# Two small-head attentions: operand format, row halves of the array and the width of a maximum

**Trace summary.** One profiled execution on the slowest core, in us unless ns is written; L12 is line 12 of the kernel. 1 busy time (PEld: TensorE's weight loads), 2 busy tenths in 40 slices (PEclk: granted clock), 3 DMA queues, 4 the chain that ended last, 5 costly groups with the idle time before them and its releaser, 6 DMA issues. The chain is left out here.

```text
span 5504.0 us, 71751 instructions
## 1 busy us (share of the span) xinstructions
PE 5013.3 (91%) x23742; PEld 2547.5 (46%) x23756; DVE 3869.9 (70%) x7722; ACT 2864.2 (52%) x6161; POOL 2478.1 (45%) x1470
## 2 busy tenths in 40 slices
PE   5699998599999988799969999999999999999956
PEld 3455555233333355433345555555555555555523
DVE  6666666788888567788845666666666666666588
ACT  3477774166776732277744444444454444444423
POOL 3466665100000011000016877777777877778800
PEclk9799999799999989899989999999999999999977
DMA  4477777622323100823263334333333333333200
GB/s 142 151 245 245 250 244 243 201 51 68 70 66 72 26 0 6 277 70 77 70 212 89 86 81 96 92 85 88 85 96 92 85 83 93 92 91 84 52 35 19
DMA packets 401493, 593.16 MB, mean 108 GB/s; under 512 B 36480, under 2 KB 251840, under 8 KB 400128
## 3 DMA queue, kind: packets, MB, share of 16 engines
q1 hardware_dynamic: 398464, 584.42, 38.1%
q10 hardware_dynamic: 2688, 4.46, 0.2%
HBM read 333.70 MB, written 221.25 MB: 101 GB/s over the span
## 5 line engine op out<-in xcount | busy, mean ns | idle before, releaser
L2404 POOL TENSOR_TENSOR la_acc<-la_acc,la_pr 128x1024 f32<-128x1024 f32 x704 | 1695.9, 2409 | 495.4 <-ACT la_pr L2362 460.0
L2362 ACT ACTIVATE la_pr<-la_s_ps 128x512 f32<-128x512 f32 x1536 | 794.1, 603 | 971.8 <-PE la_s_ps L2214 969.8
L2221 PE MATMUL la_o_ps<-la_pr,la_vf 128*64 128x512 f32 x3072 | 743.8, 605 | 0.0
L1611 DVE TENSOR_REDUCE ca_mx<-ca_m_ps 128x1 f32<-128x512 f32 x1024 | 640.3, 683 | 94.4 <-PE ca_m_ps L1429 89.2
L2213 PE MATMUL la_s_ps<-la_q_hl,la_k_hh 128*128 128x512 f32 x1536 | 691.7, 450 | 1.7 <-ACT la_q_hs L2338 1.3
L1582 ACT ACTIVATE ca_pr<-ca_s_ps 128x512 f32<-128x512 f32 x1024 | 541.0, 599 | 219.5 <-PE ca_s_ps L1444 216.2
L2431 DVE TENSOR_REDUCE la_mx<-la_m_ps 128x2 f32<-128x1024 f32 x384 | 462.9, 1205 | 216.8 <-PE la_m_ps L2196 208.9
L2214 PE MATMUL la_s_ps<-la_q_hs,la_k_l 65*128 65x512 f32 x1536 | 608.1, 396 | 0.0
L2431 DVE TENSOR_REDUCE la_mx<-la_misc 128x2 f32<-128x1024 f32 x384 | 466.0, 1214 | 0.0
L107 POOL TENSOR_TENSOR ff_ln_var_eps<-ff_ln_mv,g_eps 128x4 f32<-128x4 f32 x32 | 6.7, 209 | 1003.3 <-DVE ff_ln_mv L92 1003.3
L1429 PE MATMUL ca_m_ps<-ca_ks,ca_qs 96*128 96x512 bf16 x1024 | 403.3, 395 | 4.1 <-DVE ca_mx L1611 4.1
(11 more groups left out here) (374 smaller groups left out, 8535.6 us busy)
## 6 DMA issues: line engine op xcount, KB each, us to landing
la_k_hh<-scratch_k_high SPq DMA_DIRECT2D x128, 512.0 KB, 6.5
scratch_k_high<-sc_k_high SPq DMA_DIRECT2D x128, 256.0 KB, 2.6
scratch_k_low<-sc_k_low SPq DMA_DIRECT2D x128, 256.0 KB, 2.9
la_w_parts<-scratch_w_parts SPq DMA_DIRECT2D x64, 512.0 KB, 6.3
la_k_l<-scratch_k_low SPq DMA_DIRECT2D x64, 512.0 KB, 8.5
la_vf<-scratch_xv SPq DMA_DIRECT2D x64, 512.0 KB, 4.1
ca_ks<-scratch_kstack SPq DMA_DIRECT2D x64, 384.0 KB, 6.4
scratch_vaug<-sc_v SPq DMA_DIRECT2D x16, 1024.0 KB, 4.4
```

Source lines behind the costliest of these rows:

```text
L1611: dve.tensor_reduce(mx[:, u % 2, qt, h, half:half + 1], m_ps[:, turn_of(u, i, NM)[0], :], AX.X, ALU.max).then_inc(m_reduced, 1)
L2221: last = pe.matmul(o_ps[XD * h:XD * h + XD, :], vf[:, par, st, XD * h:XD * h + XD], pr[:, st % LAG, h, :], start=(st == 0), stop=(st == XT ...
L2362: act.activation(pr[:, st % LAG, h, :], s_ps[:, (2 * st + h) % 3, :], ACT.Exp, scale=scale).then_inc(p_done, 1)
L2404: pool.tensor_tensor(total, total, exps, ALU.add).then_inc(acc_done, 1)
```

**Timings so far.**

| what | us |
|---|---|
| time of the kernel, median of 3 (5503.40 to 5510.53) | 5507.55 |
| the profiled execution, its own time | 5506.1 |
| its span | 5504.0 |
| stretch of `ca` read below, 1150 to 1890: length | 740 |
| of it TensorE busy, VectorE busy, ScalarE busy | 726.67, 620.24, 530.88 |
| stretch of `aa`, 2320 to 2800: length | 480 |
| of it TensorE busy, VectorE busy, ScalarE busy | 448.22, 378.49, 317.06 |
| a step of `ca`: first score starts 1405.93, its exponential | 1406.42 |
| full-height f32r matmuls of the latent attention, starts apart (4022.70, 4022.93) | 0.23 |

**Computes.**

```python
# L0 cross attention; L1 self attention has the same form, scaled by 16 ** -0.5
qh = split_heads(q @ wq.T + bq)        # 8 x 16 heads x 512 x 16
kh = split_heads(k @ wk.T + bk)        # 8 x 16 heads x 1024 (ca) or 512 (aa) x 16
vh = split_heads(v @ wv.T + bv)
logits = einsum('bhqd,bhkd->bhqk', qh, kh) * inv_sqrt_depth
weights = softmax(logits, axis=-1)     # with the row maximum subtracted
out = einsum('bhqk,bhkd->bhqd', weights, vh)
return out @ wo.T + bo
```

**Modification.** Queries and keys are split into two f32r parts, high and low, instead of three bf16 parts, and kept in three slots of 16 rows: 48 rows a head of four bytes, where there were 96 rows of two. Even heads lie in rows 0 to 48 of the operand buffers, odd heads in rows 64 to 112, the last row of each being that of the shifts or of ones. A maximum step makes two tiles, of an even and an odd head, in two neighbouring banks, and one VectorE instruction reduces both. Before the first unit stand the maxima of unit 0 and 6 (`ca`) or 4 (`aa`) pairs of the next one, instead of those of two units. The turns of the shifts and of the output, and the projection, which shared a bank of their own, now take their turn in the score banks and in the pairs of maximum banks; a list made at build time says which instruction had the bank before. The row of ones is loaded by a transfer instead of a memset, and the bias is added to x by GpSimd ahead. In the input stages ScalarE writes the high part directly and VectorE makes the low part in one instruction from PSUM, in two buffers by turns, and the loop over batches is unrolled.

```diff
-QPART = [2, 1, 0, 0, 0, 1]
-KPART = [0, 0, 0, 1, 2, 1]
+QPART = [0, 1, 0]
+KPART = [0, 0, 1]
...
-                    pool.wait_ge(rest_ready, KD * n + m + 1)
-                    pool.tensor_copy(kparts[:, 1, m, :], kf[:, m, :]).then_inc(k_second, 1)
-                    pool.wait_ge(k_second, KD * n + m + 1)
-                    pool.tensor_tensor(kparts[:, 2, m, :], kf[:, m, :], kparts[:, 1, m, :], ALU.subtract).then_inc(k_third, 1)
+                    pool.tensor_tensor(kparts[:, 1, m, :], kf[:, m, :], kparts[:, 0, m, :].bitcast(F32),
+                                       ALU.subtract).then_inc(k_second, 1)
 
...
-                def split(b, full, parts, done, stored, rests):
-
-                    dve.wait_ge(stored, 16 * STORES * b)
-                    dve.tensor_copy(parts[:, 0, :, :], full[:, :, :]).then_inc(done, 1)
-                    dve.wait_ge(done, PARTS * b + 1)
-                    dve.tensor_tensor(full[:, :, :], full[:, :, :], parts[:, 0, :, :], ALU.subtract).then_inc(rest_ready, 1)
-                    dve.wait_ge(rest_ready, rests)
-                    dve.tensor_copy(parts[:, 1, :, :], full[:, :, :]).then_inc(done, 1)
-                    dve.wait_ge(done, PARTS * b + 2)
-                    dve.tensor_tensor(parts[:, 2, :, :], full[:, :, :], parts[:, 1, :, :], ALU.subtract).then_inc(done, 1)
+                def low_part(b, m, full, bias, parts, high, low):
+
+                    dve.wait_ge(high, KD * b + m + 1)
+                    dve.scalar_tensor_tensor(out=parts[:, b % 2, 1, m, :], in0=full[:, m, :], scalar=g.col(bias, m),
+                                             in1=parts[:, b % 2, 0, m, :].bitcast(F32), op0=ALU.add, op1=ALU.subtract).then_inc(low, 1)
 
...
+class Turns:
+
+
+    def __init__(self, banks):
+        self.banks, self.order, self.at = banks, [], {}
+
+    def add(self, kind, n):
+        self.at[kind, n] = len(self.order)
+        self.order.append((kind, n))
+
+    def bank(self, kind, n):
+        return self.at[kind, n] % self.banks
+
+    def before(self, kind, n):
+        i = self.at[kind, n] - self.banks
+        return self.order[i] if i >= 0 else (None, 0)
 
 
...
-    NM = GH * NT * HALVES
-    PER = NM // KT
-    assert PER == GH
-    BANKS = 3
+    MP = GH // 2 * NT * HALVES
+    assert MP == 2 * KT
     UNITS = B * GROUPS
-
-
-    SHIFT, TURN, BACK, OUT = 0, 2, 3, (3, min(4, KT - 1))
-    OUT_U = 1
+    S_BANKS = 3
+
+
+    AHEAD = {8: 6, 4: 4}[KT]
+    SHIFT, TURN, BACK, OUT, OUT_U = (MP - AHEAD) // 2, 2, 3, (0, 1, 2, 3), 1
...
+    def after(unit, kt):
+
+        if kt == SHIFT and unit + 1 < UNITS:
+            yield "shift", unit + 1
+        if kt == TURN and unit > 0:
+            yield "turn", unit - 1
+        if kt == BACK and unit > 0 and unit % 2 == 0:
+            yield "back", unit // 2 - 1
+        if kt in OUT and unit > GROUPS and unit % GROUPS == OUT_U:
+            yield "project", NT * (unit // GROUPS - 1) + OUT.index(kt)
+
+    def pairs_of(unit, kt):
+
+        first = MP * (unit + 1) + AHEAD + 2 * kt
+        return [j for j in (first, first + 1) if j < MP * UNITS]
+
+    s_turns, m_turns = Turns(S_BANKS), Turns(2)
+    m_turns.add("bias", 0)
+    for j in range(MP + AHEAD):
+        m_turns.add("max", j)
+    s_turns.add("shift", 0)
+    for unit in range(UNITS):
+        for kt in range(KT):
+            pairs = pairs_of(unit, kt)
+            for h in range(GH):
+                s_turns.add("tile", GH * (unit * KT + kt) + h)
+                if h == 1:
+                    for j in pairs[0:1]:
+                        m_turns.add("max", j)
+                    for kind, n in after(unit, kt):
+                        (s_turns if kind in ("shift", "back") else m_turns).add(kind, n)
+                if h == 2:
+                    for j in pairs[1:2]:
+                        m_turns.add("max", j)
+    m_turns.add("turn", UNITS - 1)
+    s_turns.add("back", UNITS // 2 - 1)
+    for j in range(NT):
+        m_turns.add("project", NT * (B - 1) + j)
+
...
-        qs = pool_.sb("qs", [P, GROUPS, GH, T], BF16)
-        ks = pool_.sb("ks", [P, GROUPS, GH, keys], BF16)
+        qs = pool_.sb("qs", [P, GROUPS, 2, T], F32R)
+        ks = pool_.sb("ks", [P, GROUPS, 2, keys], F32R)
...
-        m_ps = pool_.ps("m_ps", [P, BANKS, T])
-        s_ps = pool_.ps("s_ps", [P, BANKS, T])
+        m_ps = pool_.ps("m_ps", [P, 2, 2, T])
+        s_ps = pool_.ps("s_ps", [P, S_BANKS, T])
...
                 def load(b, u):
-                    sp.dma_start(qs[0:STACK, u, :, :],
-                                 io[qstack][b, u * GH:(u + 1) * GH].rearrange("h r t -> r h t")).then_inc(loaded[u], 16)
+                    for i in range(2):
+                        rows = slice(64 * i, 64 * i + STACK)
+                        heads = slice(u * GH + i, (u + 1) * GH, 2)
+                        sp.dma_start(qs[rows, u, :, :].bitcast(F32), io[qstack][b, heads].rearrange("h r t -> r h t")).then_inc(loaded[u], 16)
+                        for half in range(HALVES):
+                            sp.dma_start(ks[rows, u, :, half * T:(half + 1) * T].bitcast(F32),
+                                         io[kstack][b * HALVES + half, heads].rearrange("h r t -> r h t")).then_inc(loaded[u], 16)
                     for half in range(HALVES):
-                        n = b * HALVES + half
-                        sp.dma_start(ks[0:STACK, u, :, half * T:(half + 1) * T],
-                                     io[kstack][n, u * GH:(u + 1) * GH].rearrange("h r t -> r h t")).then_inc(loaded[u], 16)
                         sp.dma_start(vs[:, u, half * NT:(half + 1) * NT, :, :].rearrange("p k h r -> p (k h r)"),
-                                     io[vaug][n, u]).then_inc(loaded[u], 16)
-
+                                     io[vaug][b * HALVES + half, u]).then_inc(loaded[u], 16)
+
+                load(0, 0)
                 sp.dma_start(w_o[:, :, :], io[wo]).then_inc(w_loaded, 16)
-                for u in range(GROUPS):
+                load(0, 1)
+                sp.wait_ge(ones_set, 1)
+                for i in range(2):
+                    row = 64 * i + STACK
+                    sp.dma_start(ks[row:row + 1, :, :, :].rearrange("p g r (k t) -> p (g r k) t", t=T).bitcast(F32),
+                                 ones[:, :].unsqueeze(1).broadcast_to([1, GROUPS * 2 * HALVES, T])).then_inc(ones_loaded, 16)
+                for u in range(2, GROUPS):
                     load(0, u)
...
+                def score_bank(kind, n):
+
+                    before, i = s_turns.before(kind, n)
+                    if before == "tile":
+                        pe.wait_ge(p_done, i + 1)
+                    elif before == "shift":
+                        pe.wait_ge(shift_kept, i + 1)
+                    elif before == "back":
+                        pe.wait_ge(on_t_done, i + 1)
+                    return s_ps[:, s_turns.bank(kind, n), :]
+
+                def max_banks(kind, n):
+
+                    before, i = m_turns.before(kind, n)
+                    if before == "max":
+                        pe.wait_ge(m_reduced, i + 1)
+                    elif before == "turn":
+                        pe.wait_ge(on_done, i + 1)
+                    elif before == "project":
+                        pe.wait_ge(x_done, i + 1)
+                    elif before == "bias":
+                        pe.wait_ge(bias_step, KD + 2)
+                    return m_ps[:, m_turns.bank(kind, n), :, :]
+
+                def max_pair(j):
+
+                    unit, y = j // MP, j % MP
+                    u, r, qt, half = unit % GROUPS, y // (NT * HALVES), y // HALVES % NT, y % HALVES
+                    if y == 0:
+                        pe.wait_ge(loaded[u], LOADS * (unit // GROUPS + 1))
+                    out = max_banks("max", j)
+                    for i in range(2):
+                        rows = slice(64 * i, 64 * i + STACK)
+                        last = pe.matmul(out[:, i, :], qs[rows, u, r, qt * P:(qt + 1) * P], ks[rows, u, r, half * T:(half + 1) * T],
+                                         start=True, stop=True)
+                    last.then_inc(m_ready, 1)
 
...
                 def scores(unit, u, kt, h):
-                    bank, ago = turn_of(u, GH * kt + h, GH * KT)
-                    n = unit * GH * KT + GH * kt + h
-                    if not isinstance(n, int) or n >= ago:
-                        pe.wait_ge(p_done, n - ago + 1)
-                    pe.matmul(s_ps[:, bank, :], ks[0:STACK + 1, u, h, kt * P:(kt + 1) * P], qs[0:STACK + 1, u, h, :],
-                              start=True, stop=True).then_inc(s_ready, 1)
+                    rows, r = slice(64 * (h % 2), 64 * (h % 2) + STACK + 1), h // 2
+                    out = score_bank("tile", GH * (unit * KT + kt) + h)
+                    pe.matmul(out, ks[rows, u, r, kt * P:(kt + 1) * P], qs[rows, u, r, :], start=True, stop=True).then_inc(s_ready, 1)
 
...
+                for j in range(MP + AHEAD):
```

(136 more changed lines are left out.)

263 lines of the change are left out of this document (95 added, 168 removed).

**After the run.** Change in run time: -1.0%.

The changed kernel takes 5451.81 us, median of 3 (5448.98 to 5454.77), against 5507.55 before: a ratio of 0.990, 95% interval 0.9877 to 0.9922. The profiled execution spans 5450.0 us.

The account below looks back on a forecast made before the run. It took TensorE to set the attention step, with the score-bank chain limiting the new one and VectorE close behind. Sum: 5507 - 150 - 20 - 12 - 10 + 10 = 5325; predicted 5320 us, range 5240 to 5400.

Parts of the forecast that it names:

- The forecast's 0.39 us a step: Both small-head attentions: each step shortens from 2.84 to 2.45 us; 384 steps save 150 us.
- 10 were allowed: About 10 us taken back: maxima moved out of the prologue lengthen later units, and shifts take a score bank.
- The step's length: Cross-attention step of 2.45 us: fourth score waits for the first's bank, about 1.1, then its 0.24 and sums, 1.07.
- the number of matmuls in turn: Cross-attention step before: eight score and maximum matmuls in turn, 0.22 us each, take 1.77; paired on halves, about 1.2.
- the start of the cross attention: Before its first unit: memset of 13.7 us gone, 22 maximum pairs instead of 64 single maxima; 20 us saved.
- that of the self attention: Start of the self attention, with half as many keys: 12 us saved.
- the input stages: Shorter splits and larger stored rows there save 10 us.
- The way to end slower: Attention steps: no score overlap, f32r matmuls at 0.235, chained bank waits; step 3.05 us, kernel 5547 us; slower has chance 0.05.

**Why the prediction was wrong.**

The direction was right, the size was not: 56 us were measured where 187 were forecast.

**The main cause.** The forecast's 0.39 us a step were there to be won, and were: what the maxima added to a step is gone. But the change also made the rest of the step 0.21 us longer, which the forecast put at nothing, and the steps with extra work, the last units and the first ones took back 41 us where 10 were allowed. So 384 steps gave 28 us and not 150. A plain step of the cross attention was 2.85 us before and 2.46 where no maxima were left to make; after the change it is 2.67 with the maxima and without.

In both attentions the plain step is a chain through one score bank: first score, its exponential, the bank free, fourth score, weighted sums, next first score. There are four score tiles a step and three banks. The maxima and their row halves are not in this chain. With half of the cross attention's maxima left out its plain step stayed at 2.67 us; with the same maxima left out and a fourth score bank the plain steps fell to 2.21 on the mean, and 29 whole units from 677.2 to 596.6 us. With both maximum tiles of a pair on one row half, so that they run one after the other, the plain step was 2.67 as well, at full clock. Row halves for the scores were not tried alone. The change left the count of score banks at three, and so TensorE's saved time became a longer wait for the bank (0.48 us at the fourth score, 0.15 before).

The Trainium skill's "TensorEngine Tiling (Array Packing)", section "Gotcha 1: PSUM Pressure", states that row tiles write to different banks and so press on PSUM. This case agrees: the maxima hold four of the eight banks here, the scores three and the output one, and the experiment with four score banks and all the maxima had to take one from the maxima and took 5541.3 us.

**The step's length (the term that was sized wrong).** The forecast named this chain and priced it at 2.45 us: about 1.14 to the fourth score, 0.24 for it, 1.07 for the sums. It took these prices from the kernel before, with bf16 operands. For those the sum holds, in part by luck: from the fourth score to the sums it is 0.32 and not 0.24, and the sums take 1.00 to the next score and not 1.07. The last two units have no maxima left to make in the kernel before, and there a step of the cross attention is the bare chain, 2.46 us in the median:

```profile
1897.05 0.82 PE L1444 MATMUL ca_s_ps<-ca_qs,ca_ks 97*128 97x512 bf16 x3
1897.53 2.07 ACT L1582 ACTIVATE ca_pr<-ca_s_ps 128x512 f32<-128x512 f32 x4 [0.39 <-PE ca_s_ps L1444]
1898.18 0.10 PEld L1444 LDWEIGHTS ca_s_ps<-ca_qs,ca_ks 97*128 97x128 bf16 x1 [0.81 <-ACT ca_pr L1582]
...
1898.50 0.16 PEld L1453 LDWEIGHTS ca_o_ps<-ca_pr,ca_vs 128*32 128x32 f32 x8 [0.23 <-issue]
...
1899.50 0.82 PE L1444 MATMUL ca_s_ps<-ca_qs,ca_ks 97*128 97x512 bf16 x3
```

In the changed kernel the last unit has none either, and its bare chain takes 2.67 in the median:

```profile
1869.48 0.73 PE L1511 MATMUL ca_s_ps<-ca_qs,ca_ks 49*128 49x512 f32 x3
1870.08 2.06 ACT L1620 ACTIVATE ca_pr<-ca_s_ps 128x512 f32<-128x512 f32 x4 [0.60 <-PE ca_s_ps L1511]
1870.73 0.18 PEld L1511 LDWEIGHTS ca_s_ps<-ca_qs,ca_ks 49*128 49x128 f32 x1 [0.95 <-ACT ca_pr L1620]
...
1871.16 0.16 PEld L1519 LDWEIGHTS ca_o_ps<-ca_pr,ca_vs 128*32 128x32 f32 x8 [0.25 <-ACT ca_pr L1620]
...
1872.16 0.73 PE L1511 MATMUL ca_s_ps<-ca_qs,ca_ks 49*128 49x512 f32 x3
```

The two differ in two places. From the first score to the fourth it is 1.25 us for 1.13, as the exponential starts 0.60 us after the first score (0.48 before); and from the fourth score to the sums it is 0.43 for 0.32. In both a score whose weights could not be loaded ahead stands first, and loading them takes 0.18 us where bf16 took 0.10. That goes with the operand format and not with the half height: in the kernel before, an f32r score of the latent attention over all 128 rows has the same lengths, 0.19 for its weights and 0.50 for the row:

```profile
4022.36 0.19 PEld L2213 LDWEIGHTS la_s_ps<-la_q_hl,la_k_hh 128*128 128x128 f32 x1 [0.25 <-issue]
4022.36 0.50 PE L2213 MATMUL la_s_ps<-la_q_hl,la_k_hh 128*128 128x512 f32 x1
```

At 2.67 the saving is 0.18 us on the step before, not 0.39: 384 x 0.18 = 69 us instead of 150.

**Where the 0.18 came from.** The forecast said that the number of matmuls in turn, 0.22 us each, set the step before, and gave the gain to the halves. The step before was the bare chain of 2.46 us and 0.39 more. The timeline shows where they were:

```profile
1405.93 0.39 PE L1444 MATMUL ca_s_ps<-ca_qs,ca_ks 97*128 97x512 bf16 x1
...
1407.07 0.10 PEld L1444 LDWEIGHTS ca_s_ps<-ca_qs,ca_ks 97*128 97x128 bf16 x1 [0.15 <-ACT ca_pr L1582]
...
1407.32 0.10 PEld L1429 LDWEIGHTS ca_m_ps<-ca_ks,ca_qs 96*128 96x128 bf16 x1 [0.16 <-DVE ca_mx L1611]
...
1408.78 0.39 PE L1444 MATMUL ca_s_ps<-ca_qs,ca_ks 97*128 97x512 bf16 x1
```

The fourth score came as early as in the bare chain, 1.14 us after the first. But a maximum tile that waited for VectorE stood between it and the sums (1407.78), 0.71 us instead of 0.32. Now all maxima stand ahead of the fourth score, where TensorE waits anyway, and the 0.39 are gone; the f32r operands give 0.21 back. So the traces point to the order of the work as what won, and not to the count of matmuls; no run changed the order alone. The two-bank pairs may help it, since the second pair need not wait: with three single banks and all the maxima a tile ahead of the fourth score waited for VectorE, and the step was 3.17 us.

**What took 41 us back.** The forecast allowed 10 us, for shared banks and for maxima that move out of the start into later units. Of the 69 us, 28.2 are left between the first and last exponentials.

Steps with extra work took about 25 of the 41. Over the 29 units in the middle, the extra of a unit of the cross attention rose from 2.53 to 3.26 us, which makes 21 us there, and 4 in the self attention. The output's turn shared a bank with other rare jobs and now takes one of two pairs of maximum banks; the next pair waits for VectorE, and the fourth score and the sums behind it. That step grew from 3.29 to 3.73 us in spite of the shorter plain step. Without the second pair it took 2.68. Moving the second pair behind the sums only moved the wait: 5470.8 us, 19 more than the changed kernel.

The last two units took about 12. The kernel before had made all their maxima; now those of the last unit are in good part still to be made, and the bare chain is longer. From there to the last exponential it took 40.3 us for 35.0 in the cross attention and 17.9 for 15.4 in the self attention.

The first units took about 4. The exponentials now begin earlier, but the granted clock was still at half speed: it was 0.50 from 1095 to 1110, and the first three steps of the cross attention took 4.13, 4.12 and 4.03 us. In the kernel before the clock was low over the maxima ahead of the first unit (0.50 from 1098 to 1118, 0.93 from 1118 to 1138), and the first steps took 2.85.

**The start and the input stages.** Forecast 20 us for the start of the cross attention, 12 for that of the self attention and 10 for the input stages, 42 in all; found 15.9 and 5.3 between the first load and the first exponential, and 9.5 ahead of the first loads, 31 in all. That term was 11 us too large, and what it found is more than half of the gain. Going back to the maxima of two units ahead cost 28.5 us (5480.3), of which 15 were in the two starts; the rest came from the shift, which moves with it, and from a fall of the granted clock. The input stage of the self attention gained nothing: from its first query matmul to its last value matmul it took 104.4 us before and after, although VectorE's splits got shorter.

**The way to end slower.** The forecast's strongest one expected a step of 3.05 us because scores and maxima would not overlap, f32r matmuls would follow each other at 0.235 us and bank waits would chain. Scores and maxima overlap (1402.02 has one of each); f32r matmuls do follow at 0.23; the chaining of bank waits was real, but at 2.67. It had the format's cost in the matmuls' distance, which did not count, and not in the weights' load, which did.

**Right and wrong.** The direction was right. The chain through the score bank was named rightly, and its forecast length is that of the bare chain in the kernel before. What failed is the step that carried those rows over to other operands, the step that put the maxima in the way down to a count of matmuls, and the 10 us for everything that the banks and the moved maxima would cost.

**What to carry to other kernels.**

When a stage is a loop through a ring of banks, write down the chain from a tile to the next user of its bank, with everything that stands behind that user in its engine's order: work removed ahead of the wait only makes the wait longer, and work that stands behind it can be moved ahead of it for nothing. Price that chain with the operands of the kernel to come: here f32r added 0.21 us to 2.46. A stretch in which some of the work is absent, as the maxima are in the last units, shows the bare chain in the kernel before, without a run. Before packing an array or widening a reduction, count the banks that it takes; the bank may be worth more elsewhere. A once-a-unit job that moves from a bank apart into a ring blocks the ring's engine for as long as the slowest reader of that ring.

**What the runs showed of the hardware.**

Two f32r matmuls of half height, on different row halves, took 0.40 us together as a row of the timeline, as long as one of them alone (0.39 to 0.40), and their weights went in side by side (0.19 us for two).

Loading 128 columns of f32r weights took 186 ns over 49 rows, and 0.19 us over all 128 rows in the latent attention, against 97 ns for bf16 over 97 rows in the kernel before: fewer rows did not make it shorter, and the format doubled it.

The granted clock of TensorE can stay at 0.50 of full speed, 1.2 GHz, while the profile shows the engine busy nearly all the time. With the maxima on one row half the profiled execution had it at 0.50 from 1100 to 1900 us, with TensorE busy 399.27 of the 400 us from 1400 to 1800, and at 1.00 from 1950 on; a step took 4.72 us at the lower clock. In the changed kernel, after the same kind of start at 0.50, it was 0.97 from 1110 to 1130 and 1.00 afterwards, with the engine busy 690 of 720 us:

```profile
1095.00:1110.00 15.00, 15.00 (x58) 6.54 (x58) 9.43 (x8) 8.31 (x17) 5.83 (x8) 0.50 0.30 96
1110.00:1130.00 20.00, 19.05 (x118) 7.59 (x114) 17.00 (x20) 15.60 (x30) 5.14 (x5) 0.97 0.28 48
1130.00:1850.00 720.00, 690.29 (x4154) 279.74 (x4150) 596.59 (x671) 529.01 (x1010) 0.00 (x0) 1.00 0.35 66
```

(Windows of the changed kernel: length, busy us and count of PE, PEld, DVE, ACT and POOL, clock, DMA share, GB/s.)

It can also fall in the middle of such work. With the maxima of two units ahead it went from 0.99 to 0.50 near the end of the cross attention, in steps without maxima, and came back 20 us later:

```profile
1855.00:1860.00 5.00, 3.98 (x24) 1.11 (x16) 0.00 (x0) 3.81 (x9) 0.00 (x0) 0.99 0.00 0
1860.00:1865.00 5.00, 4.68 (x17) 1.18 (x20) 0.00 (x0) 3.08 (x7) 0.00 (x0) 0.50 0.00 0
```

The changed kernel, just as busy in its own steps without maxima (3.97 of 5 us from 1855 to 1860), kept 1.00 there.

The Trainium skill's "TensorE: Matmul & The Clock Gate", in the table of its section "What's actually happening", has the full clock as the state of a busy array. Most of this case's stretches agree, as the 720 us at 1.00 above; the 800 us at 0.50 with a busy engine do not, and there the measurement decides. What kept the clock down stays open.
